# Placing the normalisation of the next image, GpSimd's power and two V projections inside the units of an attention stage

### Which function is being tuned?

```python
t = _to_tokens(x)                         # (8, 1024, 384)
t = t + _L1_attn_ref(_ln_t(t), Wq, Wk, Wv, Wo, bo)

def _ln_t(v, eps=1e-05):
    m = jnp.mean(v, axis=-1, keepdims=True)
    s = jnp.var(v, axis=-1, keepdims=True)
    return (v - m) / jnp.sqrt(s + eps)

def _L1_attn_ref(x, Wq, Wk, Wv, Wo, bo):  # H = 12 heads of HD = 32
    q, k, v = ...                         # three projections, split into heads
    scores = jnp.einsum('bhqd,bhkd->bhqk', q, k) * SCALE
    probs = jax.nn.softmax(scores, axis=-1)
    out = jnp.einsum('bhqk,bhkd->bhqd', probs, v)
    return out.transpose(0, 2, 1, 3).reshape(b, n, c) @ Wo.T + bo
```

### Which lines change?

Five placements differ. No operation is added or taken out.

- The V items of units 22 and 23 are done whole in half e = 0 instead of in four pieces over both halves; the score tiles of half e = 1 then use 32-column weight loads in place of 128-column ones, and ScalarE stages the item at n = 3 instead of 6.
- The centring of the first half of the pixels is at unit 10, n = 5 and unit 11, n = 1 and 2 (it was at unit 10, n = 5, 6 and 7).
- GpSimd's power for the first half is ahead of the third pair addition of unit 16 (it was ahead of the first of unit 17).
- VectorE's transposes behind the powers are at (17, 2) and (19, 1) instead of (17, 5) and (18, 5).
- The six multiplications are at (18, 6), (19, 2), (20, 6), (21, 1), (21, 2), (22, 6) instead of (18, 6), (19, 1), (19, 2), (20, 6), (21, 1), (22, 5).

```diff
-        WHOLE = {V_UNITS[0]: 0, V_UNITS[1]: 1, V_UNITS[1] + 2: 1, VAR_AT[0]: 0, VAR_AT[1]: 0}
-        CENTRE_FROM = (5, 1)
+        WHOLE = {V_UNITS[0]: 0, V_UNITS[1]: 1, V_UNITS[1] + 2: 1, VAR_AT[0]: 0, VAR_AT[1]: 0,
+                 V_UNITS[4]: 0, V_UNITS[5]: 0}
+        CENTRE_AT = (((V_UNITS[0], 5), (V_UNITS[1], 1), (V_UNITS[1], 2)),
+                     tuple((V_UNITS[1] + 2, n) for n in (1, 2, 3)))
...
-            NORMALISE = ((18, 6), (19, 1), (19, 2), (20, 6), (21, 1), (22, 5))
+            NORMALISE = ((18, 6), (19, 2), (20, 6), (21, 1), (21, 2), (22, 6))
+            INVERT_AT = (((VAR_AT[0], 5), (VAR_AT[1], 2)), ((VAR_AT[1], 7), (VAR_AT[1] + 2, 1)))
...
                     for h in range(HALVES):
-                        k = n - CENTRE_FROM[h]
-                        if load and u == MEAN_AT[h][0] and 0 <= k < KC:
-                            centre(b + 2, h, k)
-                    if load and (u, n) in ((VAR_AT[0], 5), (VAR_AT[1], 5)):
-                        invert_std(b + 2, 0, 2 * (u - VAR_AT[0]))
+                        if load and (u, n) in CENTRE_AT[h]:
+                            centre(b + 2, h, CENTRE_AT[h].index((u, n)))
+                    if load and (u, n) in INVERT_AT[0]:
+                        invert_std(b + 2, 0, 2 * INVERT_AT[0].index((u, n)))
...
-                    if load and (u, n) in ((VAR_AT[1], 7), (VAR_AT[1] + 1, 5)):
-                        invert_std(b + 2, 1, 2 * (u - VAR_AT[1]))
+                    if load and (u, n) in INVERT_AT[1]:
+                        invert_std(b + 2, 1, 2 * INVERT_AT[1].index((u, n)))
...
-                    if load and s == 0 and u - 1 in VAR_AT:
-                        invert(b + 2, VAR_AT.index(u - 1))
+                    if load and (u, s) in ((VAR_AT[0], 2), (VAR_AT[1] + 1, 0)):
+                        invert(b + 2, 0 if u == VAR_AT[0] else 1)
```

### What did one profiled run look like?

One profiled execution on the slowest core, in us unless ns is written; L12 is line 12 of the kernel. 1 busy time (PEld: TensorE's weight loads), 2 busy tenths in 40 slices (PEclk: granted clock), 3 DMA queues, 4 the chain that ended last, 5 costly groups with the idle time before them and its releaser, 6 DMA issues. The chain is left out here.

```text
span 2721.6 us, 82721 instructions
## 1 busy us (share of the span) xinstructions
PE 2518.8 (93%) x35488; PEld 1309.0 (48%) x35488; DVE 1859.5 (68%) x2359; ACT 1544.4 (57%) x2626; POOL 1491.7 (55%) x1153
## 2 busy tenths in 40 slices
PE   4898779999999999999999999988599999999999
PEld 3555344555555545545555555544244444444444
DVE  5898569898898988888988988883333333333332
ACT  2445137676676676676767777675344444445443
POOL 3566347877887887788788777877101101011110
PEclk9889889999999999999999999999699999999999
DMA  3223132113113121131131121100301010010100
GB/s 119 78 107 139 51 102 63 41 34 103 34 34 103 33 88 51 37 109 37 36 103 37 44 80 34 51 32 2 117 24 47 24 37 32 23 46 23 46 23 24
DMA packets 67535, 152.95 MB, mean 56 GB/s; under 512 B 13314, under 2 KB 17343, under 8 KB 67199
## 3 DMA queue, kind: packets, MB, share of 16 engines
q1 hardware_dynamic: 67198, 148.05, 17.1%
HBM read 59.17 MB, written 37.75 MB: 36 GB/s over the span
## 5 line engine op out<-in xcount | busy, mean ns | idle before, releaser
L1317 DVE TENSOR_REDUCE b_mxp<-b_mx 128x4 f32<-128x2048 f32 x384 | 877.0, 2284 | 138.3 <-PE b_mx L1164 135.4
L1451 ACT ACTIVATE s_stage<-b_st 128x512 f32<-128x512 f32 x864 | 490.8, 598 | 296.3 <-PE b_st L1148 281.2
L1561 POOL TENSOR_TENSOR b_pair<-s_stage 128x512 f32<-128x512 f32 x384 | 502.6, 1330 | 215.2 <-ACT s_stage L1451 214.6
L1148 PE MATMUL b_st<-b_qst,b_kst 97*32 97x256 f16 (+2 forms) x10944 | 559.5, 277 | 31.2 <-issue 9.0
L1814 DVE TENSOR_TENSOR c_gs<-c_g,c_gs 128x512 f16<-128x512 f32 x192 | 132.8, 691 | 482.7 <-ACT c_gs L1887 482.7
L1451 ACT ACTIVATE b_ex<-b_st 128x512 f32<-128x512 f32 x672 | 388.7, 598 | 86.4 <-PE b_st L1148 64.4
L1735 PE MATMUL c_hid<-c_z,c_wi 128*128 128x512 f16 x1728 | 406.6, 381 | 11.5 <-DVE c_z L1807 11.5
L1148 PEld LDWEIGHTS b_st<-b_qst,b_kst 97*32 97x32 f16 (+2 forms) x10944 | 247.5, 96 | 340.1 <-ACT s_stage L1451 121.2
L1750 PE MATMUL c_acc<-c_gs,c_wo 128*128 128x512 f16 x1728 | 404.0, 379 | 0.0
L1561 POOL TENSOR_TENSOR b_pair<-b_ex 128x512 f32<-128x512 f32 x288 | 360.1, 1280 | 0.1
L1883 ACT ACTIVATE c_g<-c_hid,c_bias 128x512 f32<-128x512 f32 x192 | 131.4, 684 | 363.7 <-PE c_hid L1735 363.5
(11 more groups left out here) (184 smaller groups left out, 3206.6 us busy)
## 6 DMA issues: line engine op xcount, KB each, us to landing
s_first_x<-after_conv SPq DMA_DIRECT2D x9, 1536.0 KB, 7.7
b_qst<-b_staged0q SPq DMA_DIRECT2D x192, 64.0 KB, 2.0
b_kst<-b_staged0k SPq DMA_DIRECT2D x192, 64.0 KB, 2.0
b_v<-b_vstaged SPq DMA_DIRECT2D x24, 512.0 KB, 3.3
after_attention<-s_first_x SPq DMA_DIRECT2D x8, 1536.0 KB, 5.9
c_x<-after_attention SPq DMA_DIRECT2D x16, 768.0 KB, 5.3
out<-c_ob SPq DMA_DIRECT2D x16, 768.0 KB, 6.7
s_next_x<-after_conv SPq DMA_DIRECT2D x7, 1536.0 KB, 9.9
```

Source lines behind the costliest of these rows:

```text
L1148: last = nc.tensor.matmul(st[n % NST][c:c + tile, j * QUERIES:(j + 1) * QUERIES], kst[g][0:depth, s, kt * P + c:kt * P + c + tile], qst[g] ...
L1317: nc.vector.reduce_max(mxp[x % 2][:, w // 2, :, w % 2], mx[:, :, :], AX_X).then_inc(mx_taken, 1)
L1451: nc.scalar.activation(ex[u % 2][e][s][:, :], st[n % NST][:, :], ACT.Exp, scale=SCALE).then_inc(exp_ready, 1)
L1561: nc.gpsimd.tensor_tensor(pair[u % 2][s][:, :], ex[u % 2][0][s][:, :], ex[u % 2][1][s][:, :], ALU.add).then_inc(pair_ready, 1)
```

### How fast was the old version?

| | before |
|---|---|
| time, median of 3 runs | 2723.07 us (2720.8 to 2723.33) |
| time of the profiled execution | 2723.35 us |
| its span in the profile | 2721.6 us |
| mean granted TensorE clock | 0.974 of full speed |
| TensorE matmul busy | 2518.8 us (93%) |
| VectorE busy | 1859.5 us (68%) |
| ScalarE busy | 1544.4 us (57%) |
| GpSimd busy | 1491.7 us (55%) |

### What was predicted before the run?

TensorE and VectorE were taken to bound the attention stage in turn. About 1.0 us for six images and 0.3 us for seven made 8 us, giving 2715 us, between 2705 and 2723 us.

### Did it help?

New time over old: 0.9985, so close to no change.

| | before | after |
|---|---|---|
| median | 2723.20 us (2719.67 to 2726.03, 20 runs) | 2719.12 us (2712.32 to 2727.91, 20 runs) |
| ratio | | 0.9985, 95% interval 0.9978 to 0.9992 |
| span of the profiled execution | 2721.6 us | 2719.8 us |
| TensorE matmuls | 35488 | 35824 |

The kernel is 4.1 us (0.15%) faster, with an interval of 2.2 to 6.0 us: less than the 8 us that were forecast, but clear of the noise. Its 20 runs spread over 15.6 us, those of the kernel before over 6.4 us. The page hardly moves: VectorE's 384 wave reductions now wait 123.8 us instead of 138.3 us, and TensorE's wave 28.1 us instead of 35.2 us.

A forecast was written before the change was run, and what follows sets the result against it.

The forecast's parts named there:

- one that was named in half a sentence: Units 10 and 11: the moved centring spreads VectorE's load, inside a shared "perhaps 0.3 us more" per image.
- the transpose falls into the idle time: about 0.7 us per image: Unit 17: with the power about 3 us earlier, VectorE's 0.70 us transpose moves into its 2.77 us idle time.
- One multiplication leaves unit 19 for unit 21: this spreads the load: Units 19 and 21: with the second transpose leaving unit 18 and the centring, perhaps 0.3 us more per image.
- The V items, forecast at 0.3 us in each of seven images: Units 22 and 23: whole items gain at most 0.6 us, counted as 0.3 us because VectorE lags in the short half.
- The late pair additions behind the power: Unit 16: last additions delayed by 3 us, but sums needing them come in unit 17's second half; counted as nothing.
- The feared 1.5 us per image of uneven halves: Units 22 and 23 starve VectorE, then TensorE; with late additions, 1.5 us more than gained, about 2732 us; slower: 0.10.

### Why was the prediction right in its direction and twice too large?

The forecast was 2715 us, 8 us less; measured were 2719.12 us, 4.1 us less (2.2 to 6.0 by the interval). The range from 2705 to 2723 us held it. That was luck in good part: the term that was to bring half of the gain brought none, and the gain came from one that was named in half a sentence.

TensorE ends each half of a unit with a wave of scores, so the time from wave to wave in a trace is the time of a half. The distances below are such times, per image.

**Main cause.** The gain comes from the centring, the three subtractions of the mean in units 10 and 11. With that part alone the kernel took 2717.5 us against 2724.4 us, 6.9 us less (3.8 to 9.5), which is no less than the whole change. In the timelines the three halves around it take 11.84 us instead of 12.60 us in each of six images, 4.6 us in all, alone and in the full change. Three subtractions in a row had stood ahead of the reduction that TensorE's next wave waits for (1.34 us of wait); with one there and two behind it the wait is 0.21 us. The forecast put this part among small effects, at a share of 0.3 us per image, because it looked at the places where VectorE's list was full and not for the longest wait of TensorE on VectorE that comes back in every image. This term was mis-sized, at under half of its 0.76 us.

**The step that failed: "the transpose falls into the idle time: about 0.7 us per image".** The transpose behind GpSimd's power did move there, 4.4 us earlier, but VectorE did not keep the 0.7 us. Its next small operation went from 0.38 to 1.12 us in all six images: in both kernels it ended just behind the end of a GpSimd addition, and starting earlier it only waited longer. The multiplication of unit 18 had taken 1.2 us, ending behind GpSimd's additions. Now it took 1.8 us in four images, ending at the same place behind them, and 0.68 us in two, where it came in ahead of one. Units 17 to 21 were 0.13 us longer four times and 0.85 us shorter twice: 1.2 us less in all instead of 4.2. And of that 0.6 us per image belongs to the multiplication that left unit 19. With it put back there these units were 0.24 us shorter than before where the multiplication of unit 18 took 0.68 us and 0.75 us longer where it took 1.8 us. By these two numbers the power and the transposes cost the changed kernel about 2.5 us in the profiled execution, and even with all six images the short way they would have gained 1.4 us and not 4.2. A gap in VectorE's list is worth its length only if what follows does not then wait for the end of a GpSimd operation.

**"One multiplication leaves unit 19 for unit 21: this spreads the load".** It brought nothing. It saves 0.6 us in units 19 and 20, but two multiplications in unit 21 take 2.03 us and delay the staging of the K item, and the V item of unit 22 waits 0.95 us for its bank. With that multiplication back in unit 19 the wait was 0.35 us and the half 0.6 us shorter. With the power, transposes and multiplications changed alone, units 22 to 0 were 0.59 us longer in each of six images, 3.5 us.

**The V items, forecast at 0.3 us in each of seven images.** This size was right: with them alone units 22 to 0 were 0.28 us shorter in six images and 0.45 us in the seventh. But the kernel took 2723.7 us against 2724.4, no measurable gain (3.3 us less to 1.6 us more). The halves without a V item use narrower weight tiles, 336 further matmuls, and with these a fetch of instructions falls beside the start of the store of the finished image in images 1 and 6. The store then takes 6.2 to 7.7 us instead of 5.9, the load behind it and the small transfers behind that start later, and unit 8, which follows, is 2.0 us longer on average. That unit 8 waits for these transfers is inferred from their order; the trace names no releaser of the wait. Narrow tiles alone, with no V item moved, made the kernel slower (2729.1 us against 2724.0; by the ratio 3.5 us, of which 1.5 us are the tiles' own cost), and whole V items with wide tiles had no such store at all. Over four profiles each, unit 8 sums to 66.2 us with the narrow tiles and 62.8 us without, 3.5 us more, no less than the 2.7 us that the V items save. 2.3 us of it lie in the four images whose stores differ; the rest lies in images 3 and 5, whose stores were ordinary, and stays open. This was no step of the forecast; it counted instructions nowhere.

**What was right.** The late pair additions behind the power cost next to nothing, as forecast: units 17 and 18 are 0.12 us longer at most. The feared 1.5 us per image of uneven halves did not come.

By the timelines the stretches that repeat sum to -4.6 us (centring), +2.5 (power and transposes), 0 (second multiplication), -2.1 (V items) and -0.5 (unit 2), -4.7 us. Unit 8 gives back some more, 2.3 to 3.5 us by the averages above, which would leave a gain of 1.2 to 2.4 us; measured are 4.1 us, 2.2 to 6.0 by the interval. So the sum fits only at its edge, and with one profile for each kernel the share of unit 8 is not settled. In the profiled pair itself unit 8 was 5 us longer after, and the spans still differ by 1.8 us, about 1 us of it in the last image and the rest behind the attention stage.

### What carries over to other kernels?

Look first for the longest single wait of the bounding engine and for what stands ahead of its releaser in that engine's list; here splitting such a run of small operations was worth 0.76 us per image, and filling a gap elsewhere nothing. Where a VectorE operation runs beside GpSimd's, count to the end of the other engine's operation, not only the gap. In an unrolled kernel a change in the number of instructions can move the fetches onto a critical transfer, as three further fetches did here, so compare also with the count kept.

### What did the runs show of the hardware?

- A VectorE operation (128 x 16) that took 0.17 us with GpSimd idle took 0.38 or 1.12 us beside GpSimd additions, and one of 0.68 us took 1.83 us. Which engine waits can fall either way in the same program: between images the multiplication took 0.68 us and GpSimd's three additions 4.30 us, or 1.83 and 3.75 us.
- The store of 1.5 MB took 5.4 to 6.0 us, from its issue to the issue of the load that waits for it, and 6.2 to 7.7 us with a fetch of instructions in its first 2 us. That the fetch is what lengthens it is inferred from this coincidence in 48 stores and from the two runs that took the fetch away and brought it alone; it was not shown packet by packet.
- After such a stall TensorE's clock fell. The weight load that ended the stall, in the kernel after, unit 8 of image 6:

```profile
1595.21 0.59 PEld L1150 LDWEIGHTS b_st<-b_qst,b_kst 97*32 97x32 f16 x16 [2.75 <-issue]
```

The windows around it (busy time of TensorE's matmuls and weight loads, VectorE, ScalarE and GpSimd, then granted clock, DMA share, GB/s):

```profile
1591.00:1593.00 2.00, 1.76 (x36) 0.67 (x24) 1.93 (x5) 1.36 (x3) 2.00 (x3) 1.00 1.02 416
1593.00:1595.00 2.00, 0.00 (x0) 0.00 (x0) 2.00 (x2) 0.00 (x0) 2.00 (x2) 0.94 0.63 230
1595.00:1597.00 2.00, 1.76 (x28) 1.17 (x32) 1.77 (x8) 1.02 (x2) 0.23 (x1) 0.50 0.43 102
1597.00:1599.00 2.00, 2.00 (x40) 1.21 (x36) 0.03 (x1) 0.74 (x3) 0.00 (x0) 0.70 0.30 70
```

TensorE was idle for 2.75 us, and behind that it was granted 0.50 of full speed (the lower level, 1.2 GHz) for 2 us and 0.70 on average for the next 2. In the kernel before it was idle 1.51 us there, and the clock stayed at 1.00. So a stall 1.24 us longer cost 2.56 us from wave to wave (7.66 against 5.10 us).
